# An attention block and a routed feed-forward on one core: who issues the late row stores, how weight pieces are loaded, and where the routing steps stand

## The chip, the cores and the metric

One Trainium2 chip, one of its cores. The metric is the time of one execution in device microseconds (us), median of several runs.

## The reference

```python
mod = (silu(c) @ wmod).reshape(8, 6, 1, -1)          # sa, ca, ga, sb, cb, gb; ga, gb kept at 0.25 or more in size
h = layernorm(x) * (1 + ca) + sa                      # x is 8 x 512 x 256
x = x + ga * attention(h)                             # 16 heads of 16, rotary positions, causal softmax
h = layernorm(x) * (1 + cb) + sb
t = h.reshape(-1, 256)                                # 4096 tokens
prob = softmax(t @ switch_w + switch_b)               # 8 experts
routes, top = argmax(prob), max(prob)
for e in range(8):
    y = gelu(t @ w1[e] + b1[e]) @ w2[e] + b2[e]       # 256 -> 1024 -> 256
    out = where(routes == e, y, out)
x = x + gb * (out * top)
```

## The kernel before

The 4096 tokens are 32 row tiles (X, T) of 128. The program is written out by hand for five engines, each with its own order of instructions, held together by semaphores.

**Attention, to about 500 us.** 32 units U, four heads of one batch each. A unit has six shots s of scores. In unit U TensorE multiplies the scores of U and, for the maxima, those of U+1; VectorE takes the maxima (`maxima`, L1803); ScalarE takes exponentials (`exps`, L1472); GpSimd clears the future in four blocks (`clear_future`, L613); TensorE weighs the values (`weigh`, L1003). Beside this the row tiles of earlier units are projected, added, normalised and modulated (`row_hat`, `row_modulate`), and SyncE stores their rows (x1 and the normalised h) to `row_dram` (`store_rows`, L423). In the last five units (from U = FAST = 27) hand-placed steps route the first 24 tiles (EARLY): bias, best expert, mark (`onehot`), rank within the expert (`early_ranks` on TensorE), probabilities (`find_p`, stored by `store_p`), and from these the list of tokens of each gathered tile (`find_tokens`, `token`).

**Weights.** Units also split the experts' weights into two 16-bit halves, two pieces of them a unit, ScalarE the high one, GpSimd the low one (`low_piece`, L661), and SyncE stores the piece to `w_dram` (`store_piece`, L448). Later each expert's halves are loaded from there into its home in SBUF, in four pieces of 512 KB (`load_weights`, L454). The homes lie over attention's buffers, so `home_free(e)` waits for these. The first three experts (AHEAD) are loaded in units 28 to 31; the other five by `load_expert` behind the last unit, each piece waiting for the one before it:

```python
                for n in range(CHUNKS):
                    ge(sp, w_in[e], 16 * n)
                    load_weights(e, n)
                sp.wait_ge(w_in[e], 16 * CHUNKS)
                sp.sem_inc(w_ready, 1)
```

**Gathered tiles.** 39 tiles j of 128 tokens of one expert each. Tiles 0 to 16 (wave A) hold tokens of the first 24 row tiles only; the other 22 (wave B) everything left. GpSimd gathers a tile's rows from `row_dram` by an indirect DMA (`fetch`, L740) into one of five slots, five tiles ahead, and scatters the result to `out` (L827). TensorE transposes the slot (`transposes`, L1272), multiplies up (L1284) and, a tile later, down (L1299, L1301). ScalarE copies the transposed rows once `w_ready` says that the tile's expert is loaded (`keep_x`, L1608) and takes the Gelu (L1615); VectorE makes halves (L2091, L2099, L2101) and finishes the tile (`keep_y`, L2118 to L2125). The last four row tiles (28 to 31) end attention beside tiles 0 to 6, and the routing of row tiles 24 to 31 stands in `between_halves` of tiles 6 to 13. In tile 10 VectorE writes `in_tile_b` over the rows of 28 to 31, so it waits first until these are stored:

```python
                    for m in range(2):
                        dve.wait_ge(rows_stored[m], tile_stores(NT - 2))
                    link(tt(slot_b, sel, chunk, ALU.add))
```

GpSimd asks for the same, and for the late probabilities (`p_stored`, 48), ahead of the gather for tile 17. These stores are the end of SyncE's program, behind all weights:

```python
            for e in range(AHEAD, E):
                home_free(e)
                load_expert(e)
            for X in range(NT - QT, NT):
                store_rows(X)
            store_p(EARLY, NT, 3)
```

## Time and profile before

| | us |
|---|---|
| median of 3 runs | 798.81 (797.41 to 801.25) |
| the profiled execution | 800.26 |
| its span, first to last instruction | 798.5 |

| engine | busy, us | share |
|---|---|---|
| TensorE (matmul) | 666.8 | 84% |
| VectorE | 597.9 | 75% |
| ScalarE | 514.3 | 64% |
| GpSimd | 486.4 | 61% |

The mean granted TensorE clock is 0.936. In the chain that ended last TensorE has 40%, VectorE 28% and DMA 14%, of which loads of weights (`homes<-w_dram`) 11% of the span. A row of a timeline gives the start, the duration, the engine, the line and what is written from what; in brackets stands how long the engine had been idle and what is taken to have ended that. SyncE's rows (SPq) are the issues of its DMAs. Buffer numbers are left out of names.

### The profile page before, as it was taken

What the parts mean: (1) busy time and instruction counts of PE and PEld (TensorE: products, weight loads), DVE (VectorE), ACT (ScalarE), POOL (GpSimd) and SP (SyncE); (2) the same over time, 40 slices, a digit from 0 to 9 for tenths busy, and PEclk for the clock granted to TensorE, in tenths of its full rate; (3) what the DMA queues carried; (4) which work ended last, traced back from release to release, by engine and by line L of the source; (5) the groups of instructions that cost most, each with busy time, mean ns of one, the idle gap of its engine ahead of it and who ended that gap; (6) DMA issues with size and microseconds to landing.
All of it is one profiled execution on the core that took longest, in us unless ns stands there. A gap on an engine that the chain in (4) does not pass through costs nothing.

```text
span 798.5 us, 21085 instructions
## 1 busy us (share of the span) xinstructions
PE 666.8 (84%) x7360; PEld 418.3 (52%) x7360; DVE 597.9 (75%) x1199; ACT 514.3 (64%) x1056; POOL 486.4 (61%) x639
## 2 busy tenths in 40 slices
PE   6777979899999989999989886498950999999993
PEld 4432435454545545555545442286740777877772
DVE  6667888989898888888888789066740876767764
ACT  1434989889989898989989876245530344544441
POOL 4532576888888888888888779417320444434431
PEclk8877999999999999999999997599985899999998
DMA  7102423245545544435335287746564222222100
GB/s 242 56 7 50 131 92 115 83 136 122 163 129 155 151 140 145 135 119 147 119 103 142 90 244 245 226 161 201 182 194 140 75 86 76 86 61 68 56 19 1
DMA packets 66835, 97.64 MB, mean 122 GB/s; under 512 B 12708, under 2 KB 46637, under 8 KB 66608
## 3 DMA queue, kind: packets, MB, share of 16 engines
q1 hardware_dynamic: 61744, 79.44, 33.4%
q0 software_dynamic: 4992, 16.85, 6.9%
q8 instruction: 65, 1.06, 0.5%
q14 instruction: 34, 0.28, 0.1%
HBM read 69.56 MB, written 34.59 MB: 130 GB/s over the span
## 4 chain that ended last, share of the span: by engine, by line
PE 40%; DVE 28%; DMA 14%; issue 7%; POOL 4%; ACT 4%; SPq 1%; DVEq 0%; ACTq 0%; POOLq 0%
DMA homes<-w_dram 11%; DVE homes L1803 9%; PE ps_max L1284 4%; PE ps_sc L1284 4%; PE ps_b L910 4%; PE ps_nd L1299 3%; PE ps_pv L1003 3%; PE ps_pv L1299 3%; PE ps_max L956 3%; DVE homes L1772 2%; DVE homes L1778 2%; DVE homes L1788 2%; DMA row_dram<-rows 2%; PE ps_sc L990 2%; PE ps_b L932 2%
## 5 line engine op out<-in xcount | busy, mean ns | idle before, releaser
L1803 DVE TENSOR_REDUCE homes<-ps_max 128x2 f16<-128x768 f32 (+2 forms) x192 | 200.5, 1044 | 16.0 <-PE ps_max L963 15.8
L1472 ACT ACTIVATE shared<-ps_sc 128x1024 f32<-128x1024 f32 (+1 forms) x192 | 169.8, 884 | 36.0 <-PE ps_sc L990 35.5
L740 POOL DMA_INDIRECT shared<-row_dram,token x39 | 52.6, 1350 | 156.8 <-DVE shared L2125 152.3
L613 POOL TENSOR_SCALAR_AFFINE_SELECT shared<-shared 128x512 f32<-128x512 f32 x128 | 85.8, 671 | 53.6 <-ACT shared L1472 52.4
L1003 PE MATMUL ps_pv<-shared,homes 128*32 128x512 f32 (+3 forms) x1024 | 91.7, 451 | 2.9 <-POOL shared L613 2.9
L661 POOL TENSOR_TENSOR homes<-homes 128x512 f16<-128x512 f32 x64 | 75.3, 1176 | 22.2 <-ACT homes L1486 22.2
L1299 PE MATMUL ps_pv<-homes,shared 128*128 x160 | 61.4, 386 | 30.3 <-DVE shared L2101 30.2
L1284 PE MATMUL ps_max<-shared,homes 128*128 128x128 f16 x960 | 81.5, 223 | 6.2 <-ACT logits L1458 5.0
L956 PE MATMUL ps_max<-homes 64*128 64x512 f16 (+3 forms) x512 | 69.2, 307 | 19.5 <-DVE homes L1803 18.5
L1284 PEld LDWEIGHTS ps_max<-shared,homes 128*128 x960 | 68.4, 100 | 27.8 <-issue 8.7
L1284 PE MATMUL ps_sc<-shared,homes 128*128 128x128 f16 x912 | 77.1, 221 | 3.4 <-issue 3.4
L1284 PEld LDWEIGHTS ps_sc<-shared,homes 128*128 x912 | 64.6, 99 | 24.2 <-issue 5.3
L1615 ACT ACTIVATE shared<-ps_max,b_t 128x128 f32<-128x128 f32 x160 | 45.7, 368 | 47.6 <-PE ps_max L1284 46.6
L990 PE MATMUL ps_sc<-homes 64*128 64x256 f16 (+3 forms) x512 | 68.6, 305 | 6.1 <-ACT homes L1465 3.2
L1615 ACT ACTIVATE shared<-ps_sc,b_t 128x128 f32<-128x128 f32 x152 | 43.6, 369 | 46.7 <-PE ps_sc L1284 46.6
L2099 DVE CAST shared<-shared 128x512 f16<-128x512 f32 x78 | 34.7, 444 | 48.3 <-ACT shared L1615 46.6
L956 PEld LDWEIGHTS ps_max<-homes 64*128 64x128 f16 x512 | 20.4, 94 | 95.8 <-DVE homes L1803 54.6
L1299 PE MATMUL ps_nd<-homes,shared 128*128 x152 | 58.2, 383 | 3.3 <-DVE shared L2101 3.3
L827 POOL DMA_INDIRECT out<-shared,token x39 | 42.4, 1086 | 26.4 <-DVE shared L2125 16.0
L2101 DVE TENSOR_TENSOR shared<-shared 128x512 f16<-128x512 f32 x78 | 54.8, 703 | 2.7
L604 POOL TENSOR_TENSOR homes<-homes 128x512 f32<-128x512 f32 x32 | 40.8, 1275 | 16.1 <-DVE homes L1778 15.6
L1465 ACT ACTIVATE homes<-ps_sc 128x512 f16<-128x512 f16 x64 | 34.7, 594 | 21.8 <-PE ps_sc L973 21.4
(320 smaller groups left out, 1568.4 us busy)
## 6 DMA issues: line engine op xcount, KB each, us to landing
homes<-w SPq DMA_DIRECT2D x64, 256.0 KB, 3.0
w_dram<-homes SPq DMA_DIRECT2D x64, 256.0 KB, 3.3
homes<-w_dram SPq DMA_DIRECT2D x32, 512.0 KB, 4.9
row_dram<-rows SPq DMA_DIRECT2D x32, 256.0 KB, 3.5
row_dram<-mods_dram SPq DMA_DIRECT2D x32, 128.0 KB, 4.4
homes<-x SPq DMA_DIRECT2D x24, 128.0 KB, 3.4
homes<-mods_dram SPq DMA_DIRECT2D x12, 256.0 KB, 6.9
rows<-x SPq DMA_DIRECT2D x24, 128.0 KB, 4.2
```

What stands on the lines that cost most here:

```text
L613: nc.gpsimd.affine_select(out=diag, in_=diag, compare_op=ALU.is_ge, fill=0.0, base=0, pattern=[[0, HG], [1, P]], channel_multiplier=-1).th ...
L661: nc.gpsimd.tensor_tensor(lo, piece_raw(m)[0], hi, ALU.subtract).then_inc(w_lo[m % 2], 1)
L740: nc.gpsimd.indirect_dma_start(slots[:, j % NB, :], None, row_dram[0:known, :], of_slots(token, j), bounds_check=known - 1, oob_is_err=Fal ...
L956: mm(ps_max[:, j, m * L:(m + 1) * L], q_t[rows, par, pair, qt * P:(qt + 1) * P], k_t[rows, par, pair, 0:L], start=(m == 0), stop=False, sk ...
L990: last = mm(ps_sc[:, j, m * L:(m + 1) * L], k_t[rows, par, pair, kb * P:(kb + 1) * P], q_t[rows, par, pair, kb * P:S], start=(m == 0), sto ...
L1003: last = mm(ps_pv[32 * col:32 * col + 32, kb * P:S], v_sb[:, par, kb, HG * g + col, :], p_kb[:, j, m, :], start=(kb == 0), stop=(kb == QT ...
L1284: last = mm(o, w[:, :, k, f, :][:, bass.ds(e, 1), :].rearrange("p e m -> p (e m)"), tok_t[:, j % 2, piece, k, :], start=(n == 0 and f % HF ...
L1299: mm(ps_y[j % 2][:, :], hid_hi[:, j % 2, f, :], w2_both[:, :, f, :, :][:, bass.ds(e, 1), :, :].rearrange("p e a d -> p (e a d)"), start=(f ...
L1472: nc.scalar.activation(p_kb[:, :, first * L:(first + n) * L], ps_sc[:, :, 0:n * L], ACT.Exp, scale=SCALE).then_inc(exp_done, 1)
L1615: ins = nc.scalar.activation(hid[:, j % 2, f, :], ps_h[j % 2][q][:, (f % HF) * P:(f % HF + 1) * P], ACT.Gelu_apprx_tanh, bias=b1_t[:, bass ...
L1803: nc.vector.tensor_reduce(dst, ps_max[:, :, 0:n * L].rearrange("p j (m l) -> p j m l", m=n), AX.X, ALU.max).then_inc(max_done, 1)
L2101: nc.vector.tensor_tensor(hid_lo[:, j % 2, sl, :], hid[:, j % 2, sl, :], hid_hi[:, j % 2, sl, :], ALU.subtract).then_inc(hid_lo_done, 1)
```

## The change

Five things. (1) The stores of rows 28 to 31 move from the end of SyncE's program to ScalarE (`store_late`, in `before_gelu` of tiles 5 and 6), and the store of the late probabilities to ScalarE in tile 9. (2) Experts 3 to 7 are loaded with two pieces under way (`load_on`, `piece_landed`), the first two of them in the last unit, where the early experts' words on `w_ready` are now also given, ahead of the last low piece's store. (3) GpSimd clears the last block ahead of the first gather, and starts the second gather ahead of its last low half; TensorE and ScalarE take the rest of attention ahead of tile 0. (4) The marks of the first 20 tiles are made in unit 28, those of four more at the end of unit 29, `early_ranks` stands a shot earlier, and `find_p` for tiles 20 to 23 with the store of their probabilities too. (5) The count of early marks goes to tile 4.

```diff
@@ -447,19 +449,25 @@
-            def load_weights(e, n):
+            def load_weights(e, n, landed):
...
                 cols = slice(n % (CHUNKS // 2) * half, n % (CHUNKS // 2) * half + half)
-                sp.dma_start(w_all[:, e, n // (CHUNKS // 2), cols], w_dram[e, :, n // (CHUNKS // 2), cols]).then_inc(w_in[e], 16)
-
-            def load_expert(e):
-
-                for n in range(CHUNKS):
-                    ge(sp, w_in[e], 16 * n)
-                    load_weights(e, n)
-                sp.wait_ge(w_in[e], 16 * CHUNKS)
-                sp.sem_inc(w_ready, 1)
+                sp.dma_start(w_all[:, e, n // (CHUNKS // 2), cols], w_dram[e, :, n // (CHUNKS // 2), cols]).then_inc(landed, 16)
+
+            def piece_landed(g):
+
+                sp.wait_ge(piece_in[g % 2], 16 * ((g - AHEAD * CHUNKS) // 2 + 1))
+                if g % CHUNKS == CHUNKS - 1:
+                    sp.sem_inc(w_ready, 1)
+
+            def load_on(g):
+
+                if g % CHUNKS == 0:
+                    home_free(g // CHUNKS)
+                if g - 2 >= AHEAD * CHUNKS:
+                    piece_landed(g - 2)
+                load_weights(g // CHUNKS, g % CHUNKS, piece_in[g % 2])
@@ -516,7 +524,24 @@
                     home_free(n // CHUNKS)
-                    load_weights(n // CHUNKS, n % CHUNKS)
+                    load_weights(n // CHUNKS, n % CHUNKS, w_in[n // CHUNKS])
+                if U == FAST + 1:
+                    sp.wait_ge(b2_scaled, 1)
+                    sp.dma_start(b2_dram, b2_nat[:, :]).then_inc(b2_saved, 16)
+                if U == FAST + 3:
+                    store_p(EARLY - QT, EARLY, 2)
+                if U == NU - 1:
+                    load_weights(AHEAD - 1, CHUNKS - 2, w_in[AHEAD - 1])
+                    load_weights(AHEAD - 1, CHUNKS - 1, w_in[AHEAD - 1])
+                    for e in range(AHEAD - 1):
+                        sp.wait_ge(w_in[e], 16 * CHUNKS)
+                        sp.sem_inc(w_ready, 1)
+                    for X in range(NT - STORE_LAG, NT - QT):
+                        store_rows(X)
+                    sp.wait_ge(w_in[AHEAD - 1], 16 * CHUNKS)
+                    sp.sem_inc(w_ready, 1)
+                    for g in range(AHEAD * CHUNKS, AHEAD * CHUNKS + 2):
+                        load_on(g)
                 if 2 * U + 3 < 2 * NU:
@@ -533,31 +558,20 @@
                     load_mods(b)
-                if U > FAST:
+                if FAST < U < NU - 1:
                     for n in range(3 * (U - FAST - 1) + 1, 3 * (U - FAST)):
                         home_free(n // CHUNKS)
-                        load_weights(n // CHUNKS, n % CHUNKS)
+                        load_weights(n // CHUNKS, n % CHUNKS, w_in[n // CHUNKS])
                 if U == FAST + 1:
-                    sp.wait_ge(b2_scaled, 1)
-                    sp.dma_start(b2_dram, b2_nat[:, :]).then_inc(b2_saved, 16)
                     store_p(0, EARLY - QT, 1)
-                if U == FAST + 3:
-                    store_p(EARLY - QT, EARLY, 2)
-            for X in range(NT - STORE_LAG, NT - QT):
-                store_rows(X)
-            for e in range(AHEAD):
-                sp.wait_ge(w_in[e], 16 * CHUNKS)
-                sp.sem_inc(w_ready, 1)
             for m in range(2):
...
             sp.dma_start(b2_rows.rearrange("p e d -> p (e d)"), b2_dram.rearrange("e d -> (e d)").partition_broadcast(P)).then_inc(b2_spread, 16)
-            for e in range(AHEAD, E):
-                home_free(e)
-                load_expert(e)
-            for X in range(NT - QT, NT):
-                store_rows(X)
-            store_p(EARLY, NT, 3)
+            for g in range(AHEAD * CHUNKS + 2, E * CHUNKS):
+                load_on(g)
+            for g in range(E * CHUNKS - 2, E * CHUNKS):
+                piece_landed(g)
@@ -793,6 +807,7 @@
             clear_future(U, 2)
+            clear_future(U, 3)
             pool.wait_ge(pv_ps, NU - 1)
@@ -800,10 +815,10 @@
             fetch(0)
-            clear_future(U, 3)
-            for j in range(1, NB):
+            fetch(1)
+            low_piece(2 * NU - 1)
+            for j in range(2, NB):
                 fetch(j)
-            low_piece(2 * NU - 1)
             for X in range(NT - QT + 1, NT):
@@ -1054,7 +1069,7 @@
-                pe.wait_ge(early_routed, 1)
+                pe.wait_ge(early_routed, 2)
                 pe.wait_ge(route_tables, 10)
@@ -1068,6 +1083,7 @@
                 pe.wait_ge(late_onehot, 1)
+                pe.wait_ge(counted_early, 1)
                 mm(ps_late[:, 0:n * E], ahead[:, :], onehot[:, EARLY:NT, :].rearrange("p t e -> p (t e)"), start=True, stop=True)
@@ -1206,6 +1222,8 @@
                     if s == 1:
+                        if at == 3:
+                            early_ranks()
                         pe.wait_ge(att_kept, (23, 24, 26, 28, 28)[at])
@@ -1222,7 +1240,6 @@
                             project_out(27, ps_b[:, :])
-                            early_ranks()
                     if s == 3:
@@ -1368,12 +1385,12 @@
+            weigh(NU - 1, 2)
+            logit_transposes(6, ps_b)
+            weigh(NU - 1, 3)
             pe.wait_ge(routed, 2)
...
             transposes(0)
-            weigh(NU - 1, 2)
-            logit_transposes(6, ps_b)
-            weigh(NU - 1, 3)
             pe.wait_ge(exp_done, NSHOT * NU)
@@ -1564,8 +1581,6 @@
                         keep_u(U - 1)
-                        if at == 3:
-                            exp_rows(EARLY - QT, EARLY, 2)
                     if s == 1:
@@ -1596,6 +1611,10 @@
                         keep_att((25, 27)[at - 1], hi_half)
+                    if s == 5 and at == 2:
+                        exp_rows(EARLY - QT, EARLY, 2)
+                    if s == 5 and at == 4:
+                        keep_logit_t(6, ps_b)
                 high_piece(2 * U + 1)
@@ -1638,6 +1657,12 @@
                 nc.scalar.activation(h, h, ACT.Copy, scale=tail_rstd[:, t:t + 1]).then_inc(hat_done, 1)
+
+            def store_late(X):
+
+                act.wait_ge(h_done, X + 1)
+                ge(act, rows_stored[X % 2], tile_stores(X - 2))
+                act.dma_start(rows_v[X // QT][:, X % QT, :], rows[:, 1, X % QT, :]).then_inc(rows_stored[X % 2], 16)
@@ -1650,8 +1675,18 @@
                     nc.scalar.activation(logit_t_last, ps_late[:, 2 * P:3 * P], ACT.Copy).then_inc(logit_t_kept, 1)
+                if j == 5:
+                    store_late(28)
+                    store_late(29)
+                if j == 6:
+                    store_late(30)
+                    store_late(31)
                 if j == 7:
                     exp_rows(EARLY, NT, 3)
+                if j == 9:
+                    act.wait_ge(p_found, 3)
+                    act.dma_start(row_dram[EARLY * P:NT * P, AT_P:ROW].rearrange("(t p) c -> p t c", p=P),
+                                  p_rows[:, EARLY:NT, :], allow_slow_non_contiguous=True).then_inc(p_stored, 16)
@@ -1670,12 +1705,11 @@
             act.wait_ge(routed, 2)
+            keep_u(NU - 1)
+            keep_logits(6, ps_b)
             act.wait_ge(b1_kept, 1)
             need = load_need(0)
-            keep_logit_t(6, ps_b)
             keep_x(0, need)
-            keep_u(NU - 1)
-            keep_logits(6, ps_b)
             for j in range(NJ):
@@ -1945,29 +1979,33 @@
                     shift_logits(0, EARLY - QT)
+                if U == FAST + 1 and s == 0:
+                    best(0, EARLY - QT)
+                    numbered(0, EARLY - QT)
+                if U == FAST + 1 and s == 1:
+                    smallest(0, EARLY - QT)
+                if U == FAST + 1 and s == 2:
+                    marked(0, EARLY - QT, early_routed)
                 if U == FAST + 1 and s == 3:
+                    dve.wait_ge(early_routed, 1)
                     find_p(0, EARLY - QT, 1)
...
                 if U == FAST + 2 and s == 5:
-                    best(0, EARLY)
-                    numbered(0, EARLY)
-                if U == FAST + 3 and s == 0:
-                    smallest(0, EARLY)
+                    best(EARLY - QT, EARLY)
+                    numbered(EARLY - QT, EARLY)
+                    smallest(EARLY - QT, EARLY)
+                    marked(EARLY - QT, EARLY, early_routed)
                 if U == FAST + 3 and s == 1:
-                    marked(0, EARLY, early_routed)
-                if U == FAST + 3 and s == 2:
-                    dve.wait_ge(early_routed, 1)
-                    link(red(count_f, onehot[:, 0:EARLY, :].rearrange("p t e -> p e t"), AX.X, ALU.add))
-                    link(nc.vector.tensor_copy(early_count[:, :], count_f))
+                    dve.wait_ge(early_routed, 2)
+                    find_p(EARLY - QT, EARLY, 2)
                 if U == FAST + 3 and s == 3:
-                    find_p(EARLY - QT, EARLY, 2)
-                if U == FAST + 3 and s == 4:
                     dve.wait_ge(early_rank_ps, 1)
                     rank_of(0, EARLY, ps_a)
+                if U == FAST + 3 and s == 4:
+                    rows_in(0, EARLY)
                 if U == FAST + 3 and s == 5:
-                    rows_in(0, EARLY)
                     early_in_row(0)
@@ -2135,6 +2173,9 @@
                     ts(tail_shift[:, :], tail_mv[:, :, 0], -1.0, None, ALU.mult).then_inc(shift_found, 1)
+                if j == 4:
+                    link(red(count_f, onehot[:, 0:EARLY, :].rearrange("p t e -> p e t"), AX.X, ALU.add))
+                    nc.vector.tensor_copy(early_count[:, :], count_f).then_inc(counted_early, 1)
                 if j == 6:
```

SyncE from the store of the last four early probabilities on (L494 `store_p`, L448 `store_piece`, L430 loads of x, L423 row stores, L454 weights, L554 the second biases). Before:

```order
L454 DMA homes<-w_dram 128x2048 x2
L494 DMA row_dram<-p_rows 128x4x4
L448 DMA w_dram<-homes 128x1024
L423 DMA row_dram<-rows 128x512
L454 DMA homes<-w_dram 128x2048
L448 DMA w_dram<-homes 128x1024
L454 DMA homes<-w_dram 128x2048 x2
L423 DMA row_dram<-rows 128x512 x2
L554 DMA rows<-b_dram 128x2048
L454 DMA homes<-w_dram 128x2048 x20
L423 DMA row_dram<-rows 128x512 x4
L494 DMA row_dram<-p_rows 128x8x4
```

The same place in the changed program (line numbers are two or more higher):

```order
L502 DMA row_dram<-p_rows 128x4x4
L443 DMA homes<-w 128x2x256
L450 DMA w_dram<-homes 128x1024
L432 DMA rows<-x 128x256
L456 DMA homes<-w_dram 128x2048 x2
L450 DMA w_dram<-homes 128x1024
L425 DMA row_dram<-rows 128x512
L456 DMA homes<-w_dram 128x2048 x3
L425 DMA row_dram<-rows 128x512 x2
L456 DMA homes<-w_dram 128x2048 x2
L450 DMA w_dram<-homes 128x1024
L570 DMA rows<-b_dram 128x2048
```

Behind these rows come 18 weight pieces and nothing else; before there were 20, four row stores and the probabilities. The last store of a piece now stands behind three early pieces, two row stores and two pieces of expert 3.

GpSimd where the gathers begin (`clear_future`, then `fetch`, the last low half and `add_const`). Before:

```order
L655 TENSOR_TENSOR wo_gated<-homes 128x256
L613 AFFINE_SELECT shared<-shared 128x4x128
L740 DMA shared<-row_dram,token 128x772
L613 AFFINE_SELECT shared<-shared 128x512
L740 DMA shared<-row_dram,token 128x772 x4
L661 TENSOR_TENSOR homes<-homes 128x2x256
L647 TENSOR_TENSOR rows<-rows,homes 128x256 x3
```

Now:

```order
L669 TENSOR_TENSOR wo_gated<-homes 128x256
L627 AFFINE_SELECT shared<-shared 128x4x128
L627 AFFINE_SELECT shared<-shared 128x512
L754 DMA shared<-row_dram,token 128x772 x2
L675 TENSOR_TENSOR homes<-homes 128x2x256
L754 DMA shared<-row_dram,token 128x772 x3
L661 TENSOR_TENSOR rows<-rows,homes 128x256 x3
```

The last clearing stands ahead of all gathers, and the last low half behind two of five.

ScalarE in tile 5, in the changed program only:

```order
L1627 ACTIVATE shared<-ps_a 128x256
L1649 ACTIVATE shared<-ps_b 128x512
L1665 DMA row_dram<-rows 128x512 x2
L1634 ISA
L1634 ACTIVATE shared<-ps_sc,b_t 128x128
```

Two row stores stand between the copies and the Gelu of the tile; before, the Gelu followed the copies.

## Rows read from the trace of the kernel before

**Rows 1.** Window: us, PE, PEld, DVE, ACT, POOL busy, clock, DMA, GB/s.

```profile
595.00:600.00 5.00, 0.00 (x0) 0.00 (x0) 0.00 (x0) 0.00 (x0) 0.00 (x0) 0.50 0.37 115
```

**Rows 2.** Waits from 505 us: who waited for whom, us in total, times, longest.

```profile
DVE by_tile L2164 <- DMA row_dram<-rows: 28.8, 1, 28.8
```

**Rows 3.** Timeline of VectorE: start, us, engine, line, operation, [idle before].

```profile
587.84 0.41 DVE L2161 TENSOR_REDUCE by_tile<-rank_scratch 128x32 f32<-128x256 f32 x1
...
617.02 0.19 DVE L2164 TENSOR_TENSOR by_tile<-by_tile 128x32 f32<-128x32 f32 x1 [28.77 <-DMA row_dram<-rows]
```

**Rows 4.** Timeline of SyncE's DMA issues: start, us, line, issue, count.

```profile
521.88 86.50 SPq L454 DMA_DIRECT2D homes<-w_dram  x20
...
611.94 3.11 SPq L423 DMA_DIRECT2D row_dram<-rows  x4
```

**Rows 5.** TensorE, timeline of transposes(j): tiles 11, 12 and 13.

```profile
582.73 0.39 PE L1272 MATMUL ps_a<-ident,shared 128*128 128x128 f32 x2
...
588.73 0.39 PE L1272 MATMUL ps_a<-ident,shared 128*128 128x128 f32 x2
...
625.07 0.39 PE L1272 MATMUL ps_a<-ident,shared 128*128 128x128 f32 x2
```

**Rows 6.** SyncE's DMA issues around 500 us.

```profile
492.98 0.43 SPq L494 DMA_DIRECT2D row_dram<-p_rows  x1
...
509.97 0.32 SPq L448 DMA_DIRECT2D w_dram<-homes  x1
...
511.49 0.89 SPq L423 DMA_DIRECT2D row_dram<-rows  x2
```

**Rows 7.** DMA issues, 455 to 660 us: transfer, count, KB, us to landing.

```profile
row_dram<-p_rows SPq DMA_DIRECT2D x1, 8.0 KB, 7.6
```

**Rows 8.** Timeline of GpSimd: last clearings, gathers, the last low half.

```profile
497.74 0.64 POOL L613 TENSOR_SCALAR_AFFINE_SELECT shared<-shared 128x512 f32<-128x512 f32 x1
...
501.63 1.31 POOL L740 DMA_INDIRECT shared<-row_dram,token  x1 [3.25 <-DMA row_dram<-rows]
...
508.73 1.17 POOL L661 TENSOR_TENSOR homes<-homes 128x512 f16<-128x512 f32 x1
```

**Rows 9.** First tile on TensorE; last exponential and first copy on ScalarE.

```profile
505.97 0.69 PE L1272 MATMUL ps_a<-ident,shared 128*128 128x128 f32 x2 [7.08 <-DMA shared<-row_dram,token]
...
513.63 1.53 PE L1284 MATMUL ps_max<-shared,homes 128*128 128x128 f16 x12 [4.97 <-ACT logits L1458]
...
498.36 0.60 ACT L1472 ACTIVATE shared<-ps_sc 128x512 f32<-128x512 f32 x1 [1.16 <-PE ps_sc L990]
...
512.47 0.39 ACT L1608 ACTIVATE shared<-ps_a 128x256 f16<-128x256 f32 x1 [10.65 <-SPq L550]
```

**Rows 10.** VectorE's routing steps, units 29 and 30, and a wait in unit 28.

```profile
468.35 0.75 DVE L1869 TENSOR_TENSOR rank_scratch<-logits,by_tile 128x192 f32<-128x192 f32 x1
...
473.08 0.97 DVE L1803 TENSOR_REDUCE homes<-ps_max 128x2 f16<-128x768 f32 x1 [1.46 <-PE ps_max L963]
...
477.09 0.39 DVE L1963 CAST early_count<-by_expert 128x8 f16<-128x8 f32 x1
...
448.15 0.96 DVE L1803 TENSOR_REDUCE homes<-ps_max 128x2 f16<-128x768 f32 x1 [0.94 <-PE ps_max L963]
```

**Rows 11.** Gathers: the issue for tile 11, landing of all 39.

```profile
575.53 1.53 POOL L740 DMA_INDIRECT shared<-row_dram,token  x1 [4.77 <-DVE shared L2125]
...
DMA to landing us min/median/max: 2.1/4.3/5.6
```

**Rows 12.** Row stores, L423: duration of issue, ns, min/median/max; landing.

```profile
L423 SPq DMA_DIRECT2D row_dram<-rows x32: 319/374/1267, 158.3 to 614.7; - x32
...
DMA to landing us min/median/max: 2.0/3.5/9.4
```

**Rows 13.** TensorE and ScalarE idle in tile 5.

```profile
554.47 0.63 PE L1327 MATMUL ps_b<-ident,rows 128*128 128x128 f32 x4 [1.98 <-POOL rows L816]
...
550.33 1.14 ACT L1615 ACTIVATE shared<-ps_sc,b_t 128x128 f32<-128x128 f32 x4 [0.48 <-PE ps_sc L1284]
```

4 lines of the change are left out of this document (3 added, 1 removed).

## The prediction

> **What bounds the kernel now.** Three engines share the bound in attention, up to about 500 us; behind it TensorE works through 39 tiles of gathered tokens, one in about 6 us. I read the chain of waits first. From 522 to 615 us it holds no engine at all, only weight pieces landing one behind another and then row stores; so the list of waits from 505 us comes next, and its longest wait in a row that ends a path is one of 28.8 us on VectorE, for row stores [rows 2]. The timeline of VectorE shows it as one hole: its last step is at 587.84, the next at 617.02 [rows 3]. That step (line 2164, in tile 10) needs the four last row stores, because its results overwrite the rows. The reader should look at SyncE beside it: 20 weight pieces are issued over 86.50 us from 521.88, each behind the landing of the one before, and only at 611.94 do the four row stores come out [rows 4]. Their rows had been final since about 554 us: the transposes that read them started at 554.47 [rows 13]. So VectorE waits for SyncE's order. TensorE runs dry behind it: no product in the window from 595 to 600, and the granted clock there is 0.50, which is 1.2 of 2.4 GHz [rows 1].
>
> The second place is the start of the tiles. GpSimd starts the first gather at 501.63 after 3.25 us of idling [rows 8]. The row names row stores as releaser, but the wait is on several semaphores, and those stores were old; the store of the last four probabilities left at 492.98 [rows 6] and took 7.6 us to land [rows 7], which is 500.6. The first product comes at 513.63, although the gathered rows are transposed at 505.97: ScalarE's copy had waited 10.65 us for SyncE's word that the weights are in [rows 9]. SyncE gives it late, because it first waits for GpSimd's last low half (508.73 plus 1.17, issued from SyncE at 509.97), then sends two pieces and, at 511.49, two row stores [rows 6, 8].
>
> **The row stores and the late probabilities (ScalarE's queue).** The stores of rows 28 to 31 leave from ScalarE in tiles 5 and 6. All that they wait for there is already behind a wait that ScalarE had, since the copy ahead of them needs the same rows transposed. They land some 3.5 us later, 9.4 at the most [rows 12], and VectorE asks for them four tiles, some 24 us, later. The hole closes. Its size: tiles 11 and 12 start 6.0 us apart, tiles 12 and 13 36.34 [rows 5]; at 6.0, plus 0.3 for the steps of lines 2164 to 2166 that lay in the hole (the first is 0.19, the three together some 1.2, most of it beside products), it would be 6.3. **Saved: 30.0 us**; the bounds are 28.8, the idle time alone, and 30.3, with nothing added. Cost: four issues of 0.374 us (1.267 at the most) [rows 12], two a tile, so 0.75 us ahead of ScalarE's Gelu, which was idle for 0.48 before it in tile 5 [rows 13]. I take 0.3, bounds 0 and 2.5. The store of late probabilities goes in tile 9 for another such issue, beside ScalarE's idle time; needed three tiles later, 18 us against 7.6.
>
> The Trainium skill speaks against this edit: in "DMA: Bandwidth & Descriptors", section "Issuing engines are not separate DMA queues", it says that transfers started from several engines run on the same 16 DMA engines and that only the issuing time is saved. By that alone the edit is worth four issues, 1.5 us. The waits above are for an issue and not for bandwidth, so I expect the rule to hold and not to decide.
>
> **Two weight pieces under way.** At 86.50 us for 20 [rows 4] one piece takes 4.3 us, 17.3 an expert. From the inputs I worked out which experts the 17 early tiles need: six of expert 0, four of 1, one of 2, two of 3, two of 5, one of 6, one of 7. Expert 7 is first needed at tile 16, some 96 us after tile 0; now that is near 603, and before it was ready at about 612. So without the hole the old pace would have held tile 16, by up to 9 us. The new order starts the pieces near 501, 20 us earlier, and so even at the old pace ends near 590; at two under way I take 2.7 a piece (between 2.15, half, and 4.3), an end near 560. Worth 0 by itself, since the earlier start covers it; it is what keeps the 30 us from being given back.
>
> **Last clearing ahead of the gather, early word on weights.** The last clearing needs the last exponential, which ends at 498.96 [rows 9], so it ends about 499.6 against 498.4 for the one before it [rows 8]. The probabilities, issued some 8 us sooner, are no longer waited for. From the end of the wait to the start of the gather took 1.0 us (500.6 to 501.63), so the first gather starts at 500.6, 1.0 sooner; less the gain of the next part, 499.6. From its start to TensorE it took 4.34 us; three weight pieces and a row store now leave just ahead of it, and I add 1.3, the median landing against the longest [rows 11]: 505.2. The transposes take 0.69, and from the start of the copy to the first product it was 1.16 (512.47 to 513.63) [rows 9]; the word on weights is out of the way by then: 507.1 against 513.63. **Saved: 6.5 us**, bounds 2 (gather late by 5) and 9.5 (all at their shortest). Low half, second gather and three additions move past each other on GpSimd; the second gather leaves sooner than before, the others keep their place of two tiles ahead.
>
> The Trainium skill, same page, "Queues, rings and completion order", has each DMA engine go round its queues by packets. By that the gather would share with SyncE's pieces alone, whatever their number, and 1.3 would be nearly enough.
>
> **Marks of 20 tiles two units earlier.** In units 29 and 30 VectorE did six steps on all 24 tiles, from 0.75 (468.35) to 0.39 us (477.09) [rows 10], together some 3.5; about 1 comes back for four tiles, so 2.5 less where it is busy nearly all the time. In unit 28 about 2 are added, where it waited 0.94 for TensorE at 448.15; in unit 30 it waited 1.46 at 473.08, so part of the relief is lost there [rows 10]. GpSimd was busy through most of units 30 and 31 as well. I take 1.0 us earlier (used above), bounds 1 later and 2.5 earlier. The count, some 0.9 us, goes to tile 4, where I take 0.2 lost.
>
> **Sum.** 30.0 + 6.5 - 0.3 - 0.2 = 36.0. The profiled execution took 800.26 us (span 798.5), 1.45 over the median of 798.81. It would take 764.3, and the median 762.8. Measurement of this kernel cannot tell a change below about 0.5%, 4 us.
>
> **Rivals.**
> (a) The gather comes late: pieces, stores and the wide load of biases crowd the DMA engines near 500 us, and the start gains 2 instead of 6.5: 767.3. For it: a row store took 9.4 us at the longest [rows 12]. Against: gathers have never needed more than 5.6 [rows 11].
> (b) The hole stays in part: transfers, not issues, are short, and what VectorE needs still lands behind the weights. If those end near 590 as at the old pace, VectorE, which would be there near 581, waits 9 us more: 771.8. For it: a landing has taken 9.4. Against: 3.5 at the median [rows 12], and a DMA share of only 0.37 while the pieces ran alone [rows 1]. By the rule of the Trainium skill read strictly ("Issuing engines are not separate DMA queues"), with 1.5 us for the stores and 6.5 for the start, it would be 790.8; I give that 0.01 of this case's chance.
> (c) Slower than before: two pieces under way starve the gathers. The gather for tile 11 started at 575.53 and was needed at 582.73, 7.2 us later [rows 5, 11]; from a landing above 7.2 on TensorE waits, in every tile. To lose 36.0 us and more in the ten tiles in which pieces are loaded each gather would have to take 11; at 11.5 it is 7 us over 798.8: 806. Against: 5.6 at the longest with one piece under way.
> (d) The routing work moves better than I think and the gather goes at once: 4 us more, 758.8.
>
> **How the numbers follow.** Main case 0.70, (a) 0.13, (b) 0.09, (c) 0.02, (d) 0.05, and 0.01 for the change not doing what it says (the stores held on ScalarE's side): within 0.5%. The main case reaches from 759.8 to 766.8 by its bounds. The range is 756 to 769.5: it takes in (a) and (d) and leaves out (b) and (c). Faster by over 0.5%: 0.97; within: 0.01; slower: 0.02.
>
> **What would show it.** Right: no wait of VectorE above 2 us in tile 10, transposes of tiles 12 and 13 about 6.3 us apart, no granted clock of 0.50 behind the start; row stores on ScalarE's queue near 545; the last piece landed by 570; the first product near 507. Wrong: a hole anywhere in tiles 10 to 16, a first product behind 511, TensorE waiting for gathered rows, or units 28 to 31 longer than before.

## The result and the profile after

The changed kernel takes 766.26 us (median of 4 runs, 764.63 to 768.29) against 798.85 (797.41 to 801.25) measured beside it: a ratio of 0.960, 95% interval 0.957 to 0.962, 32.6 us less. The forecast was 36.0 less, so 762.8; the range to 769.5 holds the result. The profiled execution took 767.60 us, its span 765.1 against 798.5.

Two stretches tell where it came from. Up to the first product of tile 0 the span became 1.24 us shorter (513.63 to 512.39), where 6.5 were forecast; behind it 32.2 (284.9 to 252.7), where 29.5 were. So the whole is near the forecast because one term missed by 5.3 and the rest came out 2.7 better; the two have nothing to do with each other, so the closeness is luck. (Outside the span the execution took 2.5 us instead of 1.76: 0.7 lost that no row shows. Of the profiles below, e2, e3, e5, e6 and e11 have 2.5 there too, the others 2.1 to 2.2, and neither the routing nor the stores alone sorts them.)

The hole of tile 10, in VectorE's timeline (start, us, line, operation; idle time before it would stand in brackets):

```profile
585.04 0.41 DVE L2202 TENSOR_REDUCE by_tile<-rank_scratch 128x32 f32<-128x256 f32 x1
585.49 0.19 DVE L2205 TENSOR_TENSOR by_tile<-by_tile 128x32 f32<-128x32 f32 x1
585.71 0.18 DVE L2206 TENSOR_TENSOR by_tile<-by_tile 128x24 f32<-128x24 f32 x1
585.93 0.89 DVE L2207 TENSOR_TENSOR rows<-by_tile,iota_s 128x704 f16<-128x704 f32 x1
```

The step that had waited 28.77 us [rows 3] follows the one ahead of it at once. The transposes of tiles 11 to 13, in TensorE's timeline:

```profile
579.92 0.39 PE L1289 MATMUL ps_a<-ident,shared 128*128 128x128 f32 x2
585.93 0.39 PE L1289 MATMUL ps_a<-ident,shared 128*128 128x128 f32 x2
591.85 0.39 PE L1289 MATMUL ps_a<-ident,shared 128*128 128x128 f32 x2
```

Tiles 12 and 13 are 5.92 us apart instead of 36.34 [rows 5], 30.4 saved. And the clock, by windows (us, busy time of PE, PEld, DVE, ACT, POOL, granted clock, DMA share, GB/s):

```profile
500.00:510.00 10.00, 4.25 (x65) 2.22 (x61) 1.60 (x7) 4.96 (x11) 6.50 (x7) 0.67 0.95 312
595.00:600.00 5.00, 4.74 (x80) 3.90 (x79) 4.72 (x14) 1.53 (x5) 2.66 (x2) 1.00 0.28 74
```

From 595 to 600 it is 1.00 (2.4 GHz), where it was 0.50 [rows 1]. The DMA share in the first of these rows, 0.95, is what matters below.

SyncE's issues from the last piece stores on (start, time from first issue to last, line, count):

```profile
498.34 0.32 SPq L450 DMA_DIRECT2D w_dram<-homes  x1
498.77 0.37 SPq L425 DMA_DIRECT2D row_dram<-rows  x1
499.18 1.67 SPq L456 DMA_DIRECT2D homes<-w_dram  x3
501.14 1.36 SPq L425 DMA_DIRECT2D row_dram<-rows  x2
508.64 0.80 SPq L456 DMA_DIRECT2D homes<-w_dram  x2
509.54 0.40 SPq L450 DMA_DIRECT2D w_dram<-homes  x1
512.03 0.32 SPq L570 DMA_DIRECT2D rows<-b_dram  x1
515.63 51.31 SPq L456 DMA_DIRECT2D homes<-w_dram  x18
```

GpSimd, where the gathers begin:

```profile
500.15 0.64 POOL L627 TENSOR_SCALAR_AFFINE_SELECT shared<-shared 128x512 f32<-128x512 f32 x1 [1.20 <-ACT shared L1489]
502.89 0.64 POOL L627 TENSOR_SCALAR_AFFINE_SELECT shared<-shared 128x512 f32<-128x512 f32 x1 [2.11 <-ACT shared L1489]
503.98 1.31 POOL L754 DMA_INDIRECT shared<-row_dram,token  x1 [0.45 <-DVE need_e L1973]
```

And TensorE in the last unit and at tile 0:

```profile
488.61 1.78 PE L1018 MATMUL ps_pv<-shared,homes 128*32 128x256 f32 x16 [3.27 <-POOL shared L627]
...
501.02 0.84 PE L1100 MATMUL ps_a<-shared,in_row_early 128*128 128x34 f16 x24 [0.57 <-ACT shared L1572]
...
510.51 0.69 PE L1289 MATMUL ps_a<-ident,shared 128*128 128x128 f32 x2 [5.69 <-DMA shared<-row_dram,token]
512.39 1.46 PE L1301 MATMUL ps_max<-shared,homes 128*128 128x128 f16 x12 [1.19 <-DVE shared L2129]
```

The first gather starts at 503.98, not at 499.6 as forecast, and needs 6.53 us to TensorE, not the 5.6 of the forecast (4.34 before [rows 8, 9]). What follows it is as forecast: 1.88 us to the first product, without the word on weights that had cost 5.8 more [rows 9].

ScalarE in tiles 5 and 6 (ACTq rows are its DMA issues):

```profile
548.33 0.37 ACTq L1665 DMA_DIRECT2D row_dram<-rows  x1
548.44 0.59 ACT L1649 ACTIVATE shared<-ps_b 128x512 f32<-128x512 f32 x1
548.79 0.39 ACTq L1665 DMA_DIRECT2D row_dram<-rows  x1
549.52 1.15 ACT L1634 ACTIVATE shared<-ps_sc,b_t 128x128 f32<-128x128 f32 x4 [0.49 <-PE ps_sc L1301]
...
556.45 1.68 ACTq L1665 DMA_DIRECT2D row_dram<-rows  x2
558.33 1.15 ACT L1634 ACTIVATE shared<-ps_max,b_t 128x128 f32<-128x128 f32 x4 [1.94 <-DMA row_dram<-rows]
```

The pair in tile 5 costs nothing. The pair in tile 6 takes 1.68 us. Its first issue leaves at once, its second only at 557.80: `store_late(31)` waits until row 29's store has landed, which left at 548.79 and took 8.9 us. Before the Gelu behind it ScalarE idles 1.94 us.

### The profile page after: what moved, and what is told of

Read it like the earlier page. It is cut to its first block, busy times and chain, and to the rows that moved or that the text cites. A ratio compares the mean times of both kernels' runs of the same rounds, so it can differ in the third digit from the quotient of the medians.

```text
span 765.1 us, 21092 instructions
## 1 busy us (share of the span) xinstructions
PE 664.9 (87%) x7360; PEld 417.0 (55%) x7360; DVE 598.1 (78%) x1203; ACT 514.6 (67%) x1056; POOL 486.2 (64%) x639
## 4 chain that ended last, share of the span: by engine, by line
PE 46%; DVE 33%; issue 8%; POOL 4%; ACT 3%; DMA 3%; SPq 1%; DVEq 0%; ACTq 0%; POOLq 0%
DVE homes L1837 10%; PE ps_max L1301 5%; PE ps_sc L1301 5%; PE ps_b L925 4%; PE ps_pv L1316 3%; PE ps_nd L1316 3%; PE ps_pv L1018 3%; PE ps_max L971 3%; DVE homes L1806 3%; DVE homes L1812 3%; DVE homes L1822 2%; PE ps_sc L1005 2%; PE ps_b L947 2%; PE ps_b L929 2%; PE ps_sc L988 2%
## 5 line engine op out<-in xcount | busy, mean ns | idle before, releaser
L1837 DVE TENSOR_REDUCE homes<-ps_max 128x2 f16<-128x768 f32 (+2 forms) x192 | 200.4, 1044 | 14.3 <-PE ps_max L978 14.1
L971 PEld LDWEIGHTS ps_max<-homes 64*128 64x128 f16 x512 | 20.4, 94 | 96.0 <-DVE homes L1837 54.7
```

Of the source, the lines that this page charges most:

```text
L971: mm(ps_max[:, j, m * L:(m + 1) * L], q_t[rows, par, pair, qt * P:(qt + 1) * P], k_t[rows, par, pair, 0:L], start=(m == 0), stop=False, sk ...
L1837: nc.vector.tensor_reduce(dst, ps_max[:, :, 0:n * L].rearrange("p j (m l) -> p j m l", m=n), AX.X, ALU.max).then_inc(max_done, 1)
```

## The experiments

Two theories stood for the start. **D**: the first gather is slow because SyncE's pieces and row stores, sent just ahead of it, fill the DMA engines. **G**: attention itself ends later, because the moved marks (`onehot`, the routing steps of change 4) cost VectorE and GpSimd more than they give. For the rest, the question was which part of the change closes the hole. One table holds all runs; the ratio is to the kernel before measured beside each. The profiles differ by up to 3.5 us in where unit 28 starts, on code that is the same up to there (what goes with it stands in the last section), so the columns "to gather" and "to product" count from the unit's first scores (446.50 before, 446.63 after). "Landing" is from the start of the first gather to its transposes on TensorE, "rest" from the first product to the end of the span.

| kernel | ratio, 95% interval | to gather | landing | to product | rest |
|---|---|---|---|---|---|
| before | 1 | 55.1 | 4.3 | 67.1 | 284.9 |
| forecast | 0.955 | 53.1 | 5.6 | 60.6 | 255.4 |
| after | 0.960 (0.957-0.962) | 57.4 | 6.5 | 65.8 | 252.7 |
| e5, after again | 0.961 (0.958-0.964) | 56.4 | 8.1 | 66.4 | 251.9 |
| e1, routing as before | 0.958 (0.954-0.962) | 53.6 | 8.0 | 63.4 | 251.6 |
| e2, quiet start | 0.966 (0.963-0.970) | 54.7 | 4.2 | 60.8 | 257.5 |
| e3, one piece | 0.960 (0.955-0.965) | 55.5 | 7.9 | 65.3 | 252.9 |
| e4, stores on SyncE | 0.960 (0.955-0.964) | 55.8 | 8.3 | 66.0 | 251.8 |
| e6, biases first | 0.958 (0.955-0.960) | 54.7 | 4.9 | 61.5 | 251.8 |
| e7, e6 with routing as before | 0.954 (0.951-0.957) | 54.1 | 4.9 | 60.9 | 255.3 |
| e8, e3 and e4 together | 0.990 (0.987-0.993) | 58.7 | 6.4 | 67.0 | 275.3 |
| e9, before with the stores alone | 0.969 (0.963-0.976) | 55.3 | 4.2 | 67.3 | 259.2 |
| e10, e7 with stores in tile 8 | 0.956 (0.953-0.959) | 54.3 | 5.1 | 61.2 | 253.0 |
| e11, e6 with stores in tile 8 | 0.959 (0.956-0.962) | 53.9 | 6.1 | 61.8 | 251.1 |

**e1, routing as before.** Marks, count, probabilities and their waits are put back where the kernel before has them; the rest stays changed.

```diff
-                if U == FAST + 1 and s == 0:
-                    best(0, EARLY - QT)
-                    numbered(0, EARLY - QT)
...
                 if U == FAST + 2 and s == 5:
-                    best(EARLY - QT, EARLY)
+                    best(0, EARLY)
+                    numbered(0, EARLY)
...
```

> The changed kernel with the routing steps of units 28 to 30 and the count where they stood before; all else as changed. Theory G (the early marks pay for the lost start: VectorE's wide writes then fall beside GpSimd steps that TensorE waits for): the first gather starts at 501.5 or earlier instead of 503.98, the median falls by 2 to 4 us, to 762 to 764. Theory D (transfers crowd the start): the first gather still takes 6.5 us to reach TensorE. Rival M (the marks are neutral or help, as I forecast by 1 us): the median rises by 0 to 2 us and the first gather starts no earlier.

763.05 us (6 runs), not separable from the changed kernel by its interval. The first gather started 53.6 us behind unit 28's scores instead of 57.4 (56.4 in e5, the changed kernel once more), but took 8.0 us to land. So in these profiles the part of the start's miss ahead of the gather goes with the routing, and the landing's part stays.

**e2, quiet start.** Two pieces of expert 2, the stores of rows 26 and 27 and the first two pieces of expert 3 move behind the last piece store, so only one weight piece, a row store and a piece store lie just ahead of the first gather.

```diff
                 if U == NU - 1:
-                    load_weights(AHEAD - 1, CHUNKS - 2, w_in[AHEAD - 1])
-                    load_weights(AHEAD - 1, CHUNKS - 1, w_in[AHEAD - 1])
                     for e in range(AHEAD - 1):
                         sp.wait_ge(w_in[e], 16 * CHUNKS)
                         sp.sem_inc(w_ready, 1)
-                    for X in range(NT - STORE_LAG, NT - QT):
-                        store_rows(X)
...
                 store_piece(2 * U + 1)
+                if U == NU - 1:
+                    load_weights(AHEAD - 1, CHUNKS - 2, w_in[AHEAD - 1])
+                    load_weights(AHEAD - 1, CHUNKS - 1, w_in[AHEAD - 1])
+                    for X in range(NT - STORE_LAG, NT - QT):
+                        store_rows(X)
...
```

> The changed kernel, but SyncE sends the last two pieces of the third expert, row stores 26 and 27 and the first two pieces of expert 3 behind the last store of a piece, as before; the word for experts 0 and 1 stays early. Theory D (these transfers delay the first gather): the first gather reaches TensorE 4.3 to 5 us after its start instead of 6.5, the first product comes 1.5 to 2.2 us sooner, the median falls by about as much, to 764 to 765. Rival (the gather is slow for another reason, such as its own many rows): 6.5 us stays, and the median stays at 766 or rises with the wide load of biases coming later.

The gather landed in 4.2 us, from TensorE's timeline, and the first product stood 60.8 us behind unit 28's scores, the 60.6 of the forecast:

```profile
504.99 0.69 PE L1290 MATMUL ps_a<-ident,shared 128*128 128x128 f32 x2 [4.15 <-DMA shared<-row_dram,token]
506.87 1.35 PE L1302 MATMUL ps_max<-shared,homes 128*128 128x128 f16 x11 [1.19 <-DVE shared L2130]
```

Yet the kernel is slower, 768.04 us. VectorE's timeline shows where the gain went: the wide load of the second biases must wait for the row stores whose buffers it fills, so it left at 517.34 instead of 512.03. VectorE asks for the biases once, ahead of its loop over the tiles from 1 on, and the low half of tile 2's rows stands behind that:

```profile
525.03 0.42 DVE L2130 TENSOR_TENSOR shared<-ps_a,shared 128x256 f16<-128x256 f32 x1 [9.45 <-DMA rows<-b_dram]
```

What was won at the first gather (5 us) went to tile 2, whose successor started 14.3 us after it instead of 9.0. By the profiles this only cancels the gain: from unit 28's scores to the end e2 has 318.3 us and after 318.5. What makes its median slower than after's stays open. Theory D holds for the landing.

**e3, one piece under way.**

```diff
-                if g - 2 >= AHEAD * CHUNKS:
-                    piece_landed(g - 2)
+                if g - 1 >= AHEAD * CHUNKS:
+                    piece_landed(g - 1)
...
-            for g in range(E * CHUNKS - 2, E * CHUNKS):
-                piece_landed(g)
+            piece_landed(E * CHUNKS - 1)
```

> The changed kernel with one weight piece under way instead of two. My forecast (two pieces are worth 0 by themselves, since the earlier start covers it): same time within 1 us, the last piece landing near 592 instead of 567, and tile 16, at about 612, finds expert 7 loaded. Rival (the pace decides): a wait of ScalarE for the word on weights in tiles 13 to 16 and 5 to 10 us more.

763.52 us (4 runs): the same. The 18 pieces took 82.06 us from the first issue to the last instead of 51.31 and the last left at 599.65; with the 3.6 us that [rows 4] have between the last issue and the next it landed near 603.2. ScalarE took tile 16's rows at 606.69 without a wait. The landing of the first gather did not shorten (7.9).

**e4, stores on SyncE.** The four row stores and the late probabilities stand behind all pieces again; two pieces stay under way.

```diff
-                if j == 5:
-                    store_late(28)
-                    store_late(29)
-                if j == 6:
-                    store_late(30)
-                    store_late(31)
...
             for g in range(E * CHUNKS - 2, E * CHUNKS):
                 piece_landed(g)
+            for X in range(NT - QT, NT):
+                store_rows(X)
+            store_p(EARLY, NT, 3)
```

> The changed kernel with the row stores of 28 to 31 and the late probabilities back at the end of SyncE's program, two pieces under way. If the order of SyncE alone made the hole and the pieces now end at 567, the stores land by 575 and VectorE asks only at 585: no wait, same time within 1 us, so that the move to ScalarE is not needed beside the faster pieces. Rival (what I forecast in effect, that the stores' move is what closes the hole): VectorE waits in tile 10, and the time rises by over 2 us.

764.34 us (4 runs): again the same. SyncE's timeline shows the pieces done by 565.47, and VectorE asks for the rows at 583.06:

```profile
514.35 45.30 SPq L456 DMA_DIRECT2D homes<-w_dram  x18
565.47 4.79 SPq L425 DMA_DIRECT2D row_dram<-rows  x4
570.31 0.43 SPq L502 DMA_DIRECT2D row_dram<-p_rows  x1
```

So each part alone closes the hole.

**e5, after again; e6, biases first.** e5 is the changed kernel, as the yardstick on the same chip. e6 keeps the early stores of rows 26 and 27 but sends the last two pieces of expert 2 and the first two of expert 3 behind the wide load of biases.

```diff
                 if U == NU - 1:
-                    load_weights(AHEAD - 1, CHUNKS - 2, w_in[AHEAD - 1])
-                    load_weights(AHEAD - 1, CHUNKS - 1, w_in[AHEAD - 1])
                     for e in range(AHEAD - 1):
...
-                    sp.wait_ge(w_in[AHEAD - 1], 16 * CHUNKS)
-                    sp.sem_inc(w_ready, 1)
-                    for g in range(AHEAD * CHUNKS, AHEAD * CHUNKS + 2):
-                        load_on(g)
...
             sp.dma_start(b2_rows.rearrange("p e d -> p (e d)"), b2_dram.rearrange("e d -> (e d)").partition_broadcast(P)).then_inc(b2_spread, 16)
+            load_weights(AHEAD - 1, CHUNKS - 2, w_in[AHEAD - 1])
+            load_weights(AHEAD - 1, CHUNKS - 1, w_in[AHEAD - 1])
+            sp.wait_ge(w_in[AHEAD - 1], 16 * CHUNKS)
+            sp.sem_inc(w_ready, 1)
+            for g in range(AHEAD * CHUNKS, AHEAD * CHUNKS + 2):
+                load_on(g)
```

> The changed kernel itself, as the yardstick for the two beside it. Both theories: ratio 0.957 to 0.962. Theory D (the first gather is slow because weight pieces and row stores from SyncE land at the same time): from the start of the first gather to the first transposes 6.5 to 8.5 us again. Theory G (GpSimd was held up in one execution only): the first gather starts anywhere from 499 to 504, and differs from the other profiles of the same attention code by which of GpSimd's steps are slow.

> The wide load of the second biases stands ahead of the last two pieces of expert 2 and the first two of expert 3, and rows 26 and 27 are still stored early; so only row stores and the last piece store lie beside the first gather. Theory D: first gather to first transposes 4 to 5 us, row stores landed by 505 and the wide load issued near 508 instead of 512, no wait of VectorE for it; first product near 507.5, total 3 to 4 us below the changed kernel (ratio about 0.956). If the row stores alone crowd the gather: still 6 us or more, no gain. If the pieces, which start some 10 us later, come late for tile 10 or 16: a wait of ScalarE for the word on weights near 575 or 600.

e5 took 765.12 us, e6 761.96 (5 runs each, 762.12 to 766.69 and 761.12 to 765.01, so the runs overlap and the two intervals of the table meet). In both profiles the first gather starts within 0.05 us of the same time, so TensorE's rows stand side by side. e5, then e6:

```profile
508.74 0.69 PE L1289 MATMUL ps_a<-ident,shared 128*128 128x128 f32 x2 [8.06 <-DMA shared<-row_dram,token]
510.62 1.46 PE L1301 MATMUL ps_max<-shared,homes 128*128 128x128 f16 x12 [1.19 <-DVE shared L2129]
```

```profile
505.56 0.69 PE L1289 MATMUL ps_a<-ident,shared 128*128 128x128 f32 x2 [4.83 <-DMA shared<-row_dram,token]
507.44 1.46 PE L1301 MATMUL ps_max<-shared,homes 128*128 128x128 f16 x12 [1.19 <-DVE shared L2129]
```

The 3.2 us at the landing come from the pieces alone, since the row stores stand where they stood, and this time nothing gave them back: SyncE's timeline of e6 has the wide load at 504.99, right behind the last piece store.

```profile
498.47 2.44 SPq L425 DMA_DIRECT2D row_dram<-rows  x2
504.57 0.32 SPq L450 DMA_DIRECT2D w_dram<-homes  x1
504.99 0.37 SPq L564 DMA_DIRECT2D rows<-b_dram  x1
505.42 65.32 SPq L456 DMA_DIRECT2D homes<-w_dram  x22
```

**e7, biases first and routing as before.** The edits of e6 and e1 together.

> As the one before, with the routing steps and the count as in the kernel before. If the moved marks are worth the 1.0 us that the prediction took: 1 us slower than the one before. If they cost (theory G: VectorE's writes beside GpSimd's steps in the last unit): 1 to 2 us faster. Neither: the same within 0.5 us.

760.33 us (757.38 to 762.32), 1.6 below e6, which its interval doesn't separate, and 4.8 below e5, with an overlap of 0.2 in the ranges of the runs. But its rest is 3.5 longer than e6's. Of these, 2.6 lie in tiles 7 to 9: ScalarE's pair of row stores in tile 6 now held it for 3.42 us, as row 29's store took 10.7 us to land. From ScalarE's timeline:

```profile
548.62 3.42 ACTq L1663 DMA_DIRECT2D row_dram<-rows  x2
552.24 1.14 ACT L1632 ACTIVATE shared<-ps_max,b_t 128x128 f32<-128x128 f32 x4 [3.68 <-PE ps_max L1299]
```

The row names TensorE as the releaser, which had long been done; the two issues ahead of the Gelu fill the gap.

The other 1.1 us lie in tile 1, and there it is the clock. TensorE's timelines of e6, then e7:

```profile
510.61 1.86 PE L1301 MATMUL ps_max<-shared,homes 128*128 128x128 f16 x30
```

```profile
507.59 3.16 PE L1299 MATMUL ps_max<-shared,homes 128*128 128x128 f16 x30
```

TensorE had stood idle before tile 0 (4.83 us in e6, 4.89 in e7), and both begin the tiles at a granted clock of 0.50 (1.2 GHz). From 507 to 510 it is 0.50 in both, from 511 on 1.00 (2.4 GHz); but e7's first product came at 504.41 and e6's at 507.44, so e7 does more of tile 1 at the lower clock. Part of what an earlier start brought was spent there.

**e8, one piece and stores on SyncE.** The edits of e3 and e4 together.

> Both undone in the changed kernel: one piece under way, and the row stores and late probabilities at the end of SyncE. Alone neither cost anything (763.5 and 764.3). If each covers for the other, as I now think: pieces end near 600, row stores issued near 604, landed near 608; VectorE asks for them near 585, so a hole of 20 to 24 us, total 783 to 788. If the hole was closed by something else: 763 to 765.

789.06 us (7 runs): 25 us over either alone (measured on another chip, with the kernel before within 1 us of theirs), and the hole is back, in VectorE's timeline:

```profile
583.08 0.41 DVE L2194 TENSOR_REDUCE by_tile<-rank_scratch 128x32 f32<-128x256 f32 x1
605.81 0.19 DVE L2197 TENSOR_TENSOR by_tile<-by_tile 128x32 f32<-128x32 f32 x1 [22.33 <-DMA row_dram<-rows]
```

**e9, the kernel before with the stores alone.** Only `store_late` and the store of late probabilities in tile 9 are added, and the five stores at SyncE's end taken out.

> The kernel before with nothing but the five late stores on ScalarE's queue. If the prediction's account holds: the hole of tile 10 goes (-30.0), but expert 7 is still ready only near 612 while tile 16 would want it near 607, so a wait of up to 5 us remains; 769 to 774. If the loads are hastened or not needed so early: 768. If the stores are worth little by themselves: above 780.

770.24 us (4 runs), 25 less than before. The hole of tile 10 is gone, and what it had covered comes out: SyncE is not done with its 20 pieces before 610 (517.37 plus 93.02), and tile 16 needs expert 7. ScalarE, then TensorE, whose tiles 16 to 18 start 11.7 and 8.5 us apart where the other profiles have 5.6 and 7.4:

```profile
614.83 0.38 ACT L1605 ACTIVATE shared<-ps_a 128x256 f16<-128x256 f32 x1 [7.54 <-SPq L462]
```

```profile
607.16 0.39 PE L1269 MATMUL ps_a<-ident,shared 128*128 128x128 f32 x2
...
618.82 0.64 PE L1269 MATMUL ps_a<-ident,shared 128*128 128x128 f32 x2
...
627.27 0.39 PE L1269 MATMUL ps_a<-ident,shared 128*128 128x128 f32 x2
```

**e10 and e11, the second pair of stores in tile 8.** e7 and e6 with

```diff
-                if j == 6:
-                    store_late(30)
-                    store_late(31)
                 if j == 7:
                     exp_rows(EARLY, NT, 3)
+                if j == 8:
+                    store_late(30)
+                    store_late(31)
```

> As e7 (bias load first, routing as before), with the stores of rows 30 and 31 on ScalarE in tile 8 instead of 6, so that they never wait for the landing of rows 28 and 29. In e7 the pair in tile 6 held ScalarE for 3.42 us, and tiles 7 to 9 of gathered tokens started 16.3 us apart instead of 13.1. If that wait is the cause: 2 to 3 us faster than e7, transposes of tiles 7 and 8 about 6.3 us apart, total near 758, ratio 0.951; in tile 10 VectorE still does not wait. If it only shifts, since TensorE is late anyway: 760 as e7. If the later stores land behind VectorE's need: a new wait in tile 10.

> The same, but with the changed kernel's routing (marks two units earlier). Read against the run before it, this prices the marks without the other waits. If moving the marks costs, as the units of seven profiles say (1.2 to 2.4 us in unit 28, 0.4 back in unit 29): 1 to 2 us slower than the run before. If it is worth the 1.0 us forecast: 1 us faster.

760.01 and 761.91 us (6 runs each, 758.19 to 761.15 and 760.01 to 764.30). The wait is gone: the pair takes 0.82 us in e10, tiles 7 and 8 start 6.3 us apart in both (6.9 in after, 9.0 in e7), and VectorE doesn't wait in tile 10. But tiles 6 and 7 of e10 are 8.2 apart instead of 7.1, so by the profiles the rest is 2.3 us shorter, and by the ratios e10 can't be told from e7: the 758 that were expected did not come. The best versions of the study are e7, 4.8 us under e5 in the same series, and e10, which can't be told from it.

## Why the prediction was right or wrong

**Row stores on ScalarE: right in size (30.0 forecast, 30.4 measured), half wrong in the reason.** e9 shows that this part closes the hole by itself. By the rule that the prediction set against it, "Issuing engines are not separate DMA queues" in the Trainium skill's "DMA: Bandwidth & Descriptors", it would be worth 1.5 us; e9 has 25 and e8 against e3 another 25 (789.06 to 763.52), because the stores had waited to be issued at all. But the prediction put the 30 us down to this move, and e4 shows that the faster pieces close the hole without it. The two are substitutes: leaving out either one costs nothing, leaving out both costs 25 us. The prediction's own figure said so: pieces that end near 560 let SyncE's last stores go some 20 us before the need, had the sum asked.

**What the stores wait for: the step "All that they wait for there is already behind a wait that ScalarE had" failed.** The stores of rows 30 and 31 ask for the landing of rows 28's and 29's too. The landing was taken as 3.5 us [rows 12], 9.4 at the most, with a tile between; with two pieces under way row 29's took 8.9 us in after and 10.7 in e7, and the pair of issues held ScalarE for 1.68 and 3.42 us. With one piece under way (e3, e9) the same pair takes 0.97 and 0.86, no more than its issues. The price was small, 0.6 us in after (tiles 7 and 8 6.9 apart against 6.3 without the wait). ScalarE's 0.3 for the issues doesn't show.

**Two pieces under way: right in what they are worth, off in the price of one.** "Worth 0 by itself" is e3. The price of 4.3 us misreads [rows 4]: 86.50 us lie between the first issue and the last of 20 pieces, so they hold 19 gaps, of 4.5 us. The old pace had the last piece landed near 603, 13 us later than the 590 forecast, since 18 of the 20 pieces left only from 517.6 on, behind the wide load, at 4.8 us from one to the next; some 3 us were still to spare for tile 16. At two under way it was 3.0 us in after (2.7 forecast); the last left at 566.9 where the end was put near 560, harmless. That the old order would have held tile 16 by up to 9 us is e9: 7.5 us of waiting, 7.1 lost.

**The start: the step that failed.** 6.5 us were forecast, with 2 as the lower bound, and 1.2 measured (0.8 by e5, counted from unit 28). Two of the prediction's own signs of being wrong came out: a first product behind 511 (512.39), and units 28 to 31 longer than before (57.4 us from unit 28's scores to the gather against 55.1). That the total still lies in the main case's bounds, 759.8 to 766.8, is owed to the 2.7 us of the last paragraph here, which no one had reasoned for. The word on weights and the last clearing did what was said: with the old routing the first gather starts 53.6, 54.1 and 54.3 us behind unit 28's scores in e1, e7 and e10, against 55.1 and 55.3 in before and e9, 1.2 us earlier where 1.0 was taken. Two terms missed.

First, the landing: 5.6 us taken, 6.4 to 8.3 measured in the six kernels that send three pieces and three row stores ahead of the gather (after, e1, e3, e4, e5, e8), 4.2 to 6.1 in the others. This was rival (a), which had 0.13; its "against", that no gather had needed more than 5.6 [rows 11], and the DMA share of 0.37 that rival (b) leaned on [rows 1] are those of the kernel before, and the start now has 0.95. The amount sent in SyncE's rows above from 498.34 on is 3 pieces of 512 KB, 3 row stores and a piece store of 256 KB, 2.6 MB; at the 312 GB/s of the window that is an estimated 8.4 us, which ends near 507, and the gather is on TensorE 3.5 us behind that. It also fits that in the six profiles the gathered rows are on TensorE 11.1 to 12.2 us behind the issue of that piece store, whether the gather started 3.2 us behind it (e3) or 5.7 (e8): behind these transfers an earlier start of the gather was mostly lost to its wait. With one piece ahead it is 8.0 to 9.1 us (e2, e6, e7, e10, e11). By the prediction's reading of "Queues, rings and completion order" on the same page of the Trainium skill, DMA engines taking turns between queues by packets, 1.3 us on top of 4.34 would have been enough; the traces of these six, with 6.4 to 8.3, don't bear that reading out for this mix.

Second, the marks: 1.0 us earlier was taken, with 1 later as the worst bound. The eight profiles with moved marks start the gather 55.9 us behind unit 28's scores on average (53.9 to 58.7), the three with the new start and the old routing 54.0: 1.9 us later. The pairs e6 and e7, e11 and e10 say 1.6 and 1.9 us in the medians, with intervals that overlap in both. So the gather starts later in the mean, but what the marks cost in the total is not settled: from unit 28's scores to the transposes of tile 2 after and e5 need 73.7 and 73.6 us against 71.0 in e1, while e6 needs 68.4 and e11 68.8 against 69.0 in e7 and e10. The profiled e7 and e10 do start their unit 28 2.5 and 2.7 us before those of e6 and e11, but that stands ahead of all marks. Most of the later gather is in unit 28: from its first scores to unit 29's it takes 11.4 us with the old routing in all five profiles, 12.5 in half of the others and 13.8 in the rest. The prediction saw 2 us of steps added there and 0.94 idle, and still booked 1.0 us net from the relief of units 29 and 30. Unit 29 gave back 0.4, unit 30 1.0 in after and e8 and nothing in the others. VectorE's timeline of after has the steps (0.32, 1.24, 0.31, 0.32 us), of which the maxima that TensorE waits for stand behind:

```profile
446.92 0.32 DVE L1903 TENSOR_TENSOR rank_scratch<-logits,by_tile 128x160 f32<-128x160 f32 x1
447.27 1.24 DVE L1907 TENSOR_TENSOR rank_scratch<-rank_scratch,iota_e 128x160 f32<-128x160 f32 x1
...
449.76 0.31 DVE L1911 TENSOR_REDUCE by_tile<-rank_scratch 128x20 f32<-128x160 f32 x1
...
451.98 0.32 DVE L1915 TENSOR_TENSOR onehot<-iota_e,by_tile 128x160 f16<-128x160 f32 x1
```

Another 2 to 3 us come in the last unit in some executions only: TensorE waited 3.27 us for GpSimd's clearing at 488.61 in after (3.23 in e8), 1.78 in e5 and 1.48 in before. Why GpSimd falls behind in some executions of the same code stays open.

**What nobody forecast.** Tiles 6 and 7 are 7.1 us apart instead of 8.8: the wait of the transposes for GpSimd's rows went from 1.98 [rows 13] to 0.96. With 0.4 more at the hole and 0.5 for issues and count that didn't show, that is nearly all of the 2.7 by which the rest beat the forecast. It belongs to no part: e9, where only the stores moved, has 7.1, e4, where they did not, 7.2, while e3 and e10 have 8.2; whether it is the execution stays open.

## What to carry to other kernels

When a profile shows a wait for something at the end of a queue, ask for each part of a change alone whether it ends that wait. Two remedies for one wait add up to one, and the second can then be left out. A transfer's price read from a quiet stretch holds for a quiet stretch. Add up what is sent ahead of it, divide by the rate of a full window, and give the small urgent transfer the place ahead of bulk loads that nobody needs for 60 us. Price work that is moved earlier beside a busy engine at its full length there, and count its relief later only where that engine ends the path.

## What the runs showed of the hardware

From its start, the first indirect gather (five are sent one behind another) needs 4.2 to 6.1 us to TensorE with a single weight piece ahead of it and 6.4 to 8.3 with three pieces and three row stores; in after, the DMA share from 500 to 510 us was 0.95, at 312 GB/s. Weight pieces of 512 KB followed each other at 2.6 to 3.1 us with two under way and at 4.5 to 4.9 with one. The store of row 29 on ScalarE's queue took 8.9 us to land in after and 10.7 in e7, with two pieces under way, where row stores in before had a median of 3.5 [rows 12].

Executions of code that is the same up to unit 28 reached it at 443.1 to 446.6 us, and the granted clock of the first 80 us sorts them: 0.79 for 446.4 to 446.6 (before, after, e1), 0.81 for 445.9 to 446.1 (e2, e6, e11), 0.85 for 444.2 to 445.0 (e4, e5, e8) and 0.87 for 443.1 to 443.6 (e3, e7, e9, e10). From 80 to 440 us it is 1.00 in all. Why the clock differs there between executions stays open.
